# Keys and values of x and context made together in a gated cross-attention layer

## The chip, the cores and the metric

The kernel runs on the 8 cores of one Trainium2 chip. Each core computes one of the 8 batch entries by itself; the cores exchange nothing and share only the memory system. The metric is device time in microseconds of the slowest core.

## What is computed

For each batch entry, x is 256 tokens by 1024, the context likewise. The part of the reference that matters here:

```python
hidden = concatenate([context, layernorm(x)], axis=1)      # 512 tokens x 1024
q = layernorm(x) @ Wq.T                                    # 16 heads of 96
k = hidden @ Wk.T                                          # 4 heads of 96: 384 columns
v = hidden @ Wv.T                                          # 384 columns
x = x + tanh(g_xattn) * (softmax(q k^T / sqrt(96)) v) @ Wo.T
```

A feed-forward block (a squared ReLU branch of 2048, a low-rank routed branch of 512, a layernorm, a tanh gate) follows. All matrices are float32. To hold float32 accuracy, each product is made of three passes of TensorE: every operand is split into a high part (`_hi`, the float32 rounded to the engine's fp32r format) and a low part (`_lo`, the rest), and hi·hi, hi·lo and lo·hi are summed in PSUM.

## The kernel before

The program is written engine by engine with semaphores. `STEPS` (line 129), built by `steps_main`, is the order of TensorE's work; ScalarE and VectorE follow lists derived from it, after a prologue that is written out by hand for each. Every result tile of PSUM has its bank by `bank_plan` (8 banks of 128x512 float32).

The stretch of interest is the first 47 us, which makes keys and values. The weights Wk.T and Wv.T come as 8 chunks `w_kv[kc]` of 128 x 768 (384 KB each: 384 key columns, 384 value columns; "unit" kc in the code). The context comes transposed in five parts (`C_PARTS`: chunks 0, 1, 2-3, 4-5, 6-7, 128 KB a chunk). x comes as two tiles of 128 tokens (512 KB each).

- SP issues the loads in one queue: key half of chunk 0, context 0, value half of chunk 0, context 1, w1, context 2-3, w2, w3, context 4-5, w4, **x tile 0**, w5, context 6-7, w6, w7, **x tile 1**, the gate weights, then the query weights, each when its staging buffer is free (`load_unit`).
- ScalarE makes the high part of each weight chunk (`split_w`, line 550; for chunks 1 to 5, `KEYS_FIRST`, key columns and value columns apart) and of the context (`split_c`), guesses 1/sqrt(var) (`guess_rstd`, lines 585 and 587) and normalises x (`normalise`, line 597).
- GpSimd makes the low part of chunks 2 to 7 (line 742), VectorE that of chunks 0 and 1, of the context and of x (line 799), and the statistics of x (lines 915 and 826).
- TensorE takes a step `("kvA", kc)` for each chunk: context keys (line 1237; chunk 0: line 1210) as three products per key tile, weights stationary and 256 context tokens moving, in banks 0 to 2; context values (line 1246), context stationary and 384 weight columns moving, in banks 3 and 4. `("ln1T", tile, half)` (line 1136) transposes normalised x. When all eight chunks are through, x's own keys and values follow: `("vB", 0)`, three `("kB", t)`, `("vB", 1)`. A kB tile joins hi and lo of x side by side as one 512-column moving operand (line 1114) and adds one 256-column product (line 1115); the two halves of the bank are added later by VectorE (`lo_of_halves`, lines 862 and 865). A vB tile is three 384-column products a chunk (lines 1108 to 1110).
- `keep_busy` issues transposes of the identity into a spare bank (line 1127): 15 at the start, 5 and 4 within chunk 0 and 5 ahead of chunk 1 (`FILL`).

After that come the queries `("q", 0, 0)` and so on (lines 1108 to 1110 again, bank<-x_parts,w_hi), the scores and the rest. ScalarE and VectorE split each finished key and value tile into hi and lo (`kv_split`): the context's while TensorE makes the kB tiles, those of x as they finish.

Of the kernel before, what the change touches and what calls it, by code (L numbers as in the profile page):

```python
# [24 lines left out]
F32 = mybir.dt.float32  # L25
# [57 lines left out]
def steps_main():  # L83
    s = []
# [46 lines left out]
RIDERS = {("vB", 0): {4: ("ln1T", 1, 0), 6: ("ln1T", 1, 1)}, ("q", 0, 2): {2 * n + 1: ("max", 0, n // 2, n % 2) for n in range(4)},  # L131
# [50 lines left out]
def bank_plan():  # L182
    jobs = []
    for s in STEPS:
        if s == ("kvA", 0):
            jobs += [("kA", t) for t in range(HT)] + [("vA", tt) for tt in range(TT)]
        elif s[0] in ("o", "down") and s[1] == 0:
            jobs += [(s[0] + "R", tt, h) for tt in range(TT) for h in range(2)]
        elif s[0] == "pv":
            jobs += [("pv", s[1])] if s[2] == 0 else []  # L190
        elif s[0] == "fc1":
            jobs += [s[:2]] if s[2] == 0 else []
        elif s[0] not in ("kvA", "o", "oL", "down", "downL", "osplit", "lat"):
            jobs += [s]
        jobs += list(RIDERS.get(s, {}).values())
    lanes = {"kA": (0, 1, 2), "vA": (3, 4), "ln1T": (5, 6), "kB": (5, 6, 0), "vB": (7, 1),
# [44 lines left out]
KEYS_FIRST = range(U_KV + 1, U_KV + 6)  # L241
# [50 lines left out]
def layer_kernel(nc, x, ctxT, g_x, g_f, w_kv, w_q, w_o, w_fc1, w_exp, w_up, w_down, w_gate, gamma, beta, out):  # L292
    ctx = ExitStack()
    with ctx:
# [14 lines left out]
        r_x = region(16 * K)  # L309
# [3 lines left out]
        r_o = region(24 * K)  # L313

        x_parts = place("x_parts", [P, 2, KC, SEQ], F32R, r_x)
        x_hi, x_lo = x_parts[:, 0], x_parts[:, 1]
# [29 lines left out]
        c_hi = place("c_hi", [P, KC, SEQ], F32R, r_o + 8 * K)  # L346
        c_lo = place("c_lo", [P, KC, SEQ], F32R, r_o + 16 * K)
        o_hi = place("o_hi", [P, OT, SEQ], F32R, r_o)
        o_lo = place("o_lo", [P, OT, SEQ], F32R, r_o + 12 * K)
        lo_part = place("lo_part", [P, SEQ], F32, r_o + 23 * K)  # L350
# [34 lines left out]
        c_hi_done, last_c_hi, c_ready = sem("c_hi_done"), sem("last_c_hi"), sem("c_ready")  # L385
# [113 lines left out]
        def _(sp):  # L499
# [31 lines left out]
            load_x(1)  # L531
# [17 lines left out]
        def _(act):  # L549
# [57 lines left out]
            def kv_split(job, src):  # L607
                b = when_full(act, job)
                t = job[1]
                if job[0][0] == "k":  # L610

                    copy(k_hi[0:HD, t, src, :], bank[b][0:HD, 0:SEQ])
                    copy(k_hi[32 * t:32 * t + 32, 3, src, :], bank[b][HD:P, 0:SEQ]).then_inc(kv_hi, 1)
# [16 lines left out]
            split_c(3)  # L630
            split_w(4)
            split_w(5)
            guess_rstd(0)
            split_w(6)
            normalise(0, False)
            split_w(7)
            for half in range(2):
                x_split(("ln1T", 0, half), x1_hi)
            normalise(1)
            for half in range(2):  # L640
                x_split(("ln1T", 1, half), x1_hi)
# [4 lines left out]
            for t in range(HT):  # L646
                kv_split(("kA", t), 0)
            for tt in range(TT):
                kv_split(("vA", tt), 0)
# [4 lines left out]
            act.preload_act_table_set("natural_log_exp_and_others")  # L654

            for s in READ_STEPS:
# [3 lines left out]
                if kind in ("kB", "vB"):  # L660
                    kv_split(s, 1)
                elif kind == "q":
# [125 lines left out]
        def _(dve):  # L788
# [20 lines left out]
            def split_c(n):  # L809
                if n == len(C_PARTS) - 1:  # L810
                    dve.wait_ge(c_loaded[n], 16)
                    part = slice(*C_PARTS[n])
                    v_.tensor_copy(c_hi[:, part, :], c_st[:, part, :]).then_inc(last_c_hi, 1)
                    dve.wait_ge(last_c_hi, 1)
                else:
                    dve.wait_ge(c_hi_done, n + 1)
# [36 lines left out]
            halves_job = [None]  # L853

            def lo_of_halves(job, parts):

                b, _ = BANK[job]
                if halves_job[0]:
                    when_read(dve, halves_job[0])
                halves_job[0] = job  # L860
                for low, hi, r in parts:
                    op = v_.tensor_tensor(lo_part[r, :], bank[b][r, 0:SEQ], hi.bitcast(F32), ALU.subtract)
                link(op)
                for low, hi, r in parts:
                    op = v_.tensor_tensor(low, bank[b][r, SEQ:2 * SEQ], lo_part[r, :], ALU.add)  # L865
                op.then_inc(read[b], 1)

            kv_splits = [0]

            def kv_split(job, src):  # L870
                t = job[1]
# [3 lines left out]
                if job[0] == "kB":  # L875
                    r = slice(32 * t, 32 * t + 32)
                    lo_of_halves(job, ((k_lo[0:HD, t, src, :], k_hi[0:HD, t, src, :], slice(0, HD)),
                                     (k_lo[r, 3, src, :], k_hi[r, 3, src, :], slice(HD, P))))
                elif job[0] == "kA":
                    lo(k_lo[0:HD, t, src, :], bank[b][0:HD, 0:SEQ], k_hi[0:HD, t, src, :])  # L880
                    r = slice(32 * t, 32 * t + 32)
                    lo(k_lo[r, 3, src, :], bank[b][HD:P, 0:SEQ], k_hi[r, 3, src, :]).then_inc(read[b], 1)
# [23 lines left out]
            split_c(1)  # L906
            dve.wait_ge(w_hi_done, 1)
            lo(kvw_lo[:, 0, KW:KVW], w_st[:, 0, KW:KVW], kvw_hi[:, 0, KW:KVW]).then_inc(w_ready_dve, 1)
            split_w(1)
            split_c(2)  # L910
            split_c(3)
            for tt in range(TT):
# [4 lines left out]
                if tt == TT - 1:  # L917
                    for half in range(2):
                        x_split(("ln1T", 0, half), x1_hi)
                inverse(tt)  # L920
                if tt == 0:
                    split_c(4)
            for half in range(2):
                x_split(("ln1T", 1, half), x1_hi)
            for t in range(HT):
                kv_split(("kA", t), 0)
            for tt in range(TT):
                kv_split(("vA", tt), 0)
            for u in range(U_KV + 2, U_Q + RING - 1):
                split_w(u)  # L930

            waiting = None
            for s in VECTOR_STEPS:
# [3 lines left out]
                if kind in ("kB", "vB"):  # L937
                    kv_split(s, 1)
                elif kind == "q":
# [163 lines left out]
        def _(pe):  # L1103
# [36 lines left out]
            def maximum_tile(job):  # L1140
# [3 lines left out]
                if job[1:] == (0, 0, 0):  # L1144
                    pe.wait_ge(kv_hi, HT + TT + 1 + HT)
# [46 lines left out]
            for s in STEPS:  # L1192
                kind, u = s[0], unit_of(s)
                if kind == "kvA":
# [19 lines left out]
                    for part, (wp, cp) in enumerate(parts):  # L1214
                        start, stop = first and part == 0, final and part == 2
# [4 lines left out]
                        if part == 0:  # L1220
                            if C_PART[kc] == len(C_PARTS) - 1:
                                pe.wait_ge(last_c_hi, 1)
                            else:
                                pe.wait_ge(c_hi_done, C_PART[kc] + 1)
                            if U_KV + kc in KEYS_FIRST:
                                pe.wait_ge(key_cols_hi, kc)
                            else:
                                pe.wait_ge(w_hi_done, kc + 1)
# [6 lines left out]
                        for t in range(HT) if not first else ():  # L1235
                            b = BANK["kA", t][0]
                            op = mm(bank[b][:, 0:SEQ], wp[:, t * P:(t + 1) * P], cp[:, kc, :], start=start, stop=stop)
                            if stop:
                                op.then_inc(full[b], 1)
                        if part == 2:  # L1240
                            unit_split(pe, U_KV + kc)
                        elif part == 0 and U_KV + kc in KEYS_FIRST:
                            pe.wait_ge(w_hi_done, kc + 1)
                        for tt in range(TT):
                            b = BANK["vA", tt][0]
                            op = mm(bank[b][:, 0:KV * HD], cp[:, kc, tt * P:(tt + 1) * P], wp[:, KW:KVW],
                                    start=start, stop=stop)
                            if stop:
                                op.then_inc(full[b], 1)
                elif kind in ("ln1T", "ln2T"):  # L1250
                    transpose_rows(s)
                elif kind in ("kB", "vB"):

                    first_of_tile = {("vB", 0): 0, ("kB", 0): 1}.get(s)
                    if first_of_tile is not None:
                        when_read(pe, ("ln1T", first_of_tile, 0))
                    b = when_free(s)
                    for kc in range(KC):
                        wh, wl = split_slot(True, U_KV + kc), split_slot(False, U_KV + kc)
                        if first_of_tile is not None and kc == KC // 2:  # L1260
                            when_read(pe, ("ln1T", first_of_tile, 1))
                        if kind == "kB":
                            c = slice(s[1] * P, (s[1] + 1) * P)
# [176 lines left out]
```

## Time and profile before

| what | value |
|---|---|
| median of 3 timed runs | 300.67 us (299.65, 300.67, 300.68) |
| profiled execution, slowest core (core 2): its span, the only time given for it | 300.0 us |
| the other cores' spans in it | 296.0 to 298.3 us |
| TensorE busy | 287.8 us, 96% |
| ScalarE, VectorE, GpSimd busy | 57%, 53%, 69% |
| all waits of TensorE that end in a named release | 4.6 us, all before 48 us |

The span of a core runs from its first to its last instruction; the metric follows the slowest core. The busy time of TensorE counts matmuls whose ends overlap the next one's start, so the distance between the starts of consecutive matmuls is the cost of one in a stream, and not its listed duration.

### The profile page before, as it was taken

The page shows a single profiled execution, that of the slowest core. Times are in us where ns is not written, and L with a number is a line of the kernel's source. Part 1 is how long each engine was busy: PE and PEld are TensorE (multiplying, and loading weights), DVE is VectorE, ACT ScalarE, POOL GpSimd, SP SyncE. Part 2 cuts the span into 40 slices and gives each one's busy share as a digit, 9 for nine tenths or more (in the row PEclk, how much of TensorE's full clock was granted, in tenths as well). Part 3 has the DMA queues.
Part 4 walks back from the last instruction along what each step waited for, and adds up shares of the span by engine and source line. Part 5 has one row for each costly group of instructions (what it writes and reads, how often), then busy time and mean ns, then how long its engine had stood idle before and what let it go on. Part 6 is the DMA issues. An engine that isn't in the chain of part 4 may idle for free.

```text
span 300.0 us, 4235 instructions; the slowest of 8 cores (296.0 to 300.0 us)
## 1 busy us (share of the span) xinstructions
PE 287.8 (96%) x1561; PEld 246.2 (82%) x1561; DVE 159.7 (53%) x288; ACT 170.0 (57%) x283; POOL 206.7 (69%) x113
## 2 busy tenths in 40 slices
PE   7889999999999999999999999999999999999990
PEld 7778999988988988778888877898888888888780
DVE  4337339674584976876464633597666500000375
ACT  3536697457768878988651571546656544344200
POOL 0267065769787799983979323497899899998600
PEclk9999999999999999999999999999999999999997
DMA  6997015531240141352356284154756768686003
GB/s 149 281 286 264 9 51 160 172 134 45 72 141 9 63 140 40 109 188 89 93 187 168 50 271 143 26 184 140 211 151 200 203 190 228 222 205 206 12 20 120
DMA packets 13508, 42.24 MB, mean 141 GB/s; under 512 B 1840, under 2 KB 3120, under 8 KB 13488
## 3 DMA queue, kind: packets, MB, share of 16 engines
q1 hardware_dynamic: 13200, 41.98, 46.9%
q8 instruction: 12, 0.20, 0.3%
q14 instruction: 8, 0.07, 0.1%
q10 hardware_dynamic: 288, 0.00, 0.0%
HBM read 40.93 MB, written 1.05 MB: 140 GB/s over the span
## 4 chain that ended last, share of the span: by engine, by line
PE 78%; ACT 5%; DMA 4%; POOL 4%; DVE 4%; SPq 2%; issue 1%; DVEq 0%; ACTq 0%
PE bank L1108 15%; PE bank L1110 14%; PE bank L1109 14%; PE bank L1114 10%; PE bank L1115 5%; DMA kv_st<-in_w_kv 4%; PE bank L1147 2%; PE bank L1338 2%; PE bank L1352 2%; PE bank L1339 2%; PE bank L1340 2%; PE bank L1353 2%; PE bank L1354 2%; POOL p_lo L742 2%; POOL w_lo L742 2%; ACT w_hi L550 1%
## 5 line engine op out<-in xcount | busy, mean ns | idle before, releaser
L742 POOL TENSOR_TENSOR w_lo<-w_st,w_hi 128x1024 fp32r<-128x1024 f32 x57 | 138.0, 2438 | 46.4 <-ACT w_hi L550 46.4
L550 ACT ACTIVATE w_hi<-w_st 128x1024 fp32r<-128x1024 f32 x57 | 59.6, 1052 | 22.8 <-PE bank L1110 16.1
L1114 PE MATMUL bank<-x_parts,w_hi 128*128 128x512 f32 x128 | 45.8, 402 | 0.0
L1115 PE MATMUL bank<-x_parts,w_lo 128*128 128x256 f32 x128 | 35.9, 281 | 0.0
L742 POOL TENSOR_TENSOR p_lo<-t,p_hi 128x512 fp32r<-128x512 f32 x24 | 30.7, 1292 | 4.3 <-ACT p_hi L683 4.2
L1114 PEld LDWEIGHTS bank<-x_parts,w_hi 128*128 128x128 f32 x128 | 24.1, 188 | 6.1 <-POOL w_lo L742 0.3
L1108 PE MATMUL bank<-x_parts,w_hi 128*128 128x256 f32 x96 | 27.4, 286 | 0.2 <-DVE k_lo L865 0.2
L1109 PE MATMUL bank<-x_parts,w_hi 128*128 128x256 f32 x96 | 27.1, 282 | 0.0
L1110 PE MATMUL bank<-x_parts,w_lo 128*128 128x256 f32 x96 | 27.1, 282 | 0.0
L952 DVE TENSOR_REDUCE row_max<-bank 128x1 f32<-128x512 f32 x32 | 21.6, 690 | 8.6 <-PE bank L1147 8.1
L1115 PEld LDWEIGHTS bank<-x_parts,w_lo 128*128 128x128 f32 x128 | 24.2, 189 | 0.0
L799 DVE TENSOR_TENSOR extra_lo<-w_st,extra_hi 128x1024 fp32r<-128x1024 f32 x1 | 2.6, 2576 | 40.1 <-ACT extra_hi L550 40.1
L1108 PE MATMUL bank<-w_hi,h_hi 128*128 128x512 f32 x60 | 23.4, 389 | 0.0
L1110 PE MATMUL bank<-w_hi,h_lo 128*128 128x512 f32 x60 | 23.3, 389 | 0.0
L1109 PE MATMUL bank<-w_lo,h_hi 128*128 128x512 f32 x60 | 23.3, 389 | 0.0
L1108 PEld LDWEIGHTS bank<-x_parts,w_hi 128*128 128x128 f32 x96 | 18.3, 191 | 0.7 <-issue 0.5
L1109 PEld LDWEIGHTS bank<-x_parts,w_hi 128*128 128x128 f32 x96 | 18.3, 191 | 0.6
L726 ACT ACTIVATE bank<-t 128x256 f32<-128x256 f32 x16 | 6.2, 389 | 21.8 <-DVE t L1065 21.8
L1110 PEld LDWEIGHTS bank<-x_parts,w_lo 128*128 128x128 f32 x96 | 18.3, 191 | 0.0
L680 ACT ACTIVATE t<-bank 128x512 f32<-128x512 f32 x24 | 14.4, 598 | 6.4 <-PE bank L1340 6.2
L1065 DVE TENSOR_REDUCE t<-bank 128x256 f32<-128x512 f32 x16 | 11.1, 691 | 12.6 <-PE bank L1115 12.5
L550 ACT ACTIVATE q_hi<-bank 96x256 fp32r<-96x256 f32 (+1 forms) x24 | 9.1, 380 | 14.3 <-PE bank L1110 14.2
(196 smaller groups left out, 712.1 us busy)
## 6 DMA issues: line engine op xcount, KB each, us to landing
w_st<-in_w_down SPq DMA_DIRECT2D x20, 512.0 KB, 4.7
w_st<-in_w_up SPq DMA_DIRECT2D x16, 512.0 KB, 4.2
w_st<-in_w_q SPq DMA_DIRECT2D x12, 512.0 KB, 4.2
w_st<-in_w_o SPq DMA_DIRECT2D x12, 512.0 KB, 3.4
w_st<-in_w_fc SPq DMA_DIRECT2D x4, 512.0 KB, 4.0
kv_st<-in_w_kv SPq DMA_DIRECT2D x4, 384.0 KB, 13.7
w_st<-in_w_kv SPq DMA_DIRECT2D x3, 384.0 KB, 8.9
rows<-in_x SPq DMA_DIRECT2D x2, 512.0 KB, 14.6
```

What stands on the lines that cost most here:

```text
L550: copy = lambda o, i_: nc.scalar.activation(o, i_, ACT.Copy)
L680: nc.scalar.activation(t32[:, k % TRING, :], bank[b][:, :], ACT.Exp, scale=SCALE)
L726: nc.scalar.activation(bank[b][:, 0:SEQ], t32[:, n % TRING, 0:SEQ], ACT.Relu).then_inc(relu_done, 1)
L742: return nc.gpsimd.tensor_tensor(out_, x32, hi.bitcast(F32), ALU.subtract)
L952: v_.reduce_max(row_max[:, tt * GROUP + h:tt * GROUP + h + 1], bank[b][:, :], AX.X).then_inc(read[b], 1)
L1065: v_.reduce_sum(tile, bank[b][:, :].rearrange("p (a s) -> p s a", a=2), AX.X).then_inc(sum_done, 1)
L1108: mm(out_, w, m, start=first, stop=False)
L1109: mm(out_, w, ml, start=False, stop=False)
L1110: return mm(out_, wl, m, start=False, stop=final)
L1114: mm(bank_.rearrange("p (a s) -> p a s", a=2), w, parts, start=first, stop=False)
L1115: return mm(bank_[:, 0:SEQ], wl, parts[:, 0, :], start=False, stop=final)
L1147: mm(bank[b][:, :], q_hi[g % 2][0:HD, h, tt * P:(tt + 1) * P], k_hi[0:HD, g, :, :].rearrange("p c s -> p (c s)"), start=True, stop=True).t ...
```

## The change

1. x's tiles are loaded earlier: tile 0 ahead of context 1 and w1, tile 1 after w2 and ahead of w3. Nothing is added to or taken from what is loaded.
2. TensorE's order becomes: kvA 0, kvA 1, the transposes of x tile 0, kvA 2, values of tile 0 for chunks 0 to 2 (`vx`), kvA 3, the transposes of tile 1, values of tile 0 for chunk 3, keys of x for chunks 0 to 3 (`kx`, 36 products of 256 columns), values of tile 1 for chunks 0 to 3, and then `joint` for chunks 4 to 7.
3. `joint` takes one key operand of 512 columns, 256 of the context and 256 of x (`cx[:, low::2, kc, :]`), three products for each of the three key tiles, and the values of all four token tiles, three products of 384 columns each. All of a chunk's operands lie in one tensor `cx`. In the last chunk the four value tiles are finished first, one after the other, then the three key tiles.
4. The keys of context and x share banks 0 to 2 (columns 0-255 and 256-511). `kB`, `lo_of_halves` and `lo_part` are gone: ScalarE and VectorE split each key tile for both sources at once, 512 columns at a time, at the end (`KV_JOBS`), behind the first three query weights.
5. ScalarE's and VectorE's prologues are reordered for the earlier x: ScalarE's `guess_rstd(0)` stands ahead of `split_w(1)`, its `guess_rstd(1)` ahead of `split_w(3)`. The high part of the last context part moves from VectorE to ScalarE. `KEYS_FIRST` shrinks to chunks 1 to 3.
6. The filler ahead of chunk 1 grows from 5 to 12 transposes.

```diff
-FILL = {"value_hi": 5, "value_lo": 4, "chunk_1": 5}
+FILL = {"value_hi": 5, "value_lo": 4, "chunk_1": 12}
+ALONE = (0, 1, 2, 3)
+KV_JOBS = [("vB", 1), ("vB", 0), ("vA", 0), ("vA", 1)] + [("kA", t) for t in range(HT)]
...
-    for kc in range(KC):
-        s += [("kvA", kc)]
-        s += [("ln1T", 0, half) for half in range(2)] if kc == KC - 2 else []
-    s += [("vB", 0)] + [("kB", t) for t in range(HT)] + [("vB", 1)]
+    s = [("kvA", 0), ("kvA", 1), ("ln1T", 0, 0), ("ln1T", 0, 1), ("kvA", 2), ("vx", 0, (0, 1, 2)), ("kvA", 3)]
+    s += [("ln1T", 1, 0), ("ln1T", 1, 1), ("vx", 0, (3,)), ("kx", ALONE), ("vx", 1, ALONE)]
+    s += [("joint", kc) for kc in range(len(ALONE), KC)]
...
             sp.dma_start(w_st[:, 0, KW:KVW], first[:, KW:KVW]).then_inc(w_loaded[0], 16)
+            load_x(0)
             load_ctx(1)
             load_unit(1)
             load_ctx(2)
             load_unit(2)
+            load_x(1)
             load_unit(3)
             load_ctx(3)
             load_unit(4)
-            load_x(0)
             load_unit(5)
             load_ctx(4)
             load_unit(6)
             load_unit(7)
-            load_x(1)
...
             split_c(1)
+            guess_rstd(0)
             split_w(1)
+            normalise(0, False)
             split_c(2)
             split_w(2)
+            for half in range(2):
+                x_split(("ln1T", 0, half), x1_hi)
+            guess_rstd(1)
             split_w(3)
+            normalise(1, False)
             split_c(3)
...
+            x_statistics(0)
+            split_c(1)
+            inverse(0)
+            split_w(1)
+            split_c(2)
+            for half in range(2):
+                x_split(("ln1T", 0, half), x1_hi)
+            x_statistics(1)
+            inverse(1)
+            split_c(3)
...
+                    def key_tile(t, part):
+                        w, low = parts[part]
+                        both = bank[BANK["kA", t][0]][:, :].rearrange("p (c s) -> p c s", c=2)
+                        return mm(both, w[:, t * P:(t + 1) * P], cx[:, low::2, kc, :],
+                                  start=False, stop=final and part == 2)
```

## Rows read from the trace of the kernel before

**Rows 1.** Cores: span and mean granted clock of two of them.

```profile
core 1: 296.0 us, clock 0.995
core 2: 300.0 us, clock 0.994
```

**Rows 2.** TensorE's waits before 70 us: total, times, longest.

```profile
PE bank L1237 <- ACT kvw_hi L550: 1.7, 3, 0.6
...
PE bank L1246 <- ACT kvw_hi L550: 0.8, 1, 0.8
PE bank L1237 <- DVE c_lo L799: 0.4, 1, 0.4
```

**Rows 3.** Chain of work that ended last: the longest piece ahead of 47 us.

```profile
7.45 13.39 DMA kv_st<-in_w_kv
```

**Rows 4.** Timeline of TensorE, core 2: start, length, line, operands, count.

```profile
5.45 0.84 PE L1210 MATMUL bank<-c_lo,kvw_hi 128*128 128x256 f32 x3
6.08 0.56 PE L1210 MATMUL bank<-c_hi,kvw_lo 128*128 128x256 f32 x3
...
9.68 0.71 PE L1127 MATMUL bank<-ident 128*128 128x128 f32 x5
10.14 0.60 PE L1237 MATMUL bank<-c_hi,kvw_hi 128*128 128x256 f32 x3
...
13.12 0.60 PE L1237 MATMUL bank<-c_hi,kvw_hi 128*128 128x256 f32 x3 [0.61 <-ACT kvw_hi L550]
...
15.55 0.52 PE L1237 MATMUL bank<-c_hi,kvw_hi 128*128 128x256 f32 x3
15.91 0.52 PE L1246 MATMUL bank<-kvw_hi,c_hi 128*128 128x384 f32 x2
16.26 0.52 PE L1237 MATMUL bank<-c_lo,kvw_hi 128*128 128x256 f32 x3
...
26.80 1.04 PE L1136 MATMUL bank<-ident,xn 128*128 128x128 f32 x8
...
29.79 0.34 PE L1108 MATMUL bank<-kvw_hi,x_parts 128*128 128x384 f32 x1
...
34.85 0.39 PE L1114 MATMUL bank<-x_parts,kvw_hi 128*128 128x512 f32 x1
35.08 0.28 PE L1115 MATMUL bank<-x_parts,kvw_lo 128*128 128x256 f32 x1
...
47.66 0.35 PE L1108 MATMUL bank<-x_parts,w_hi 128*128 128x256 f32 x1 [0.17 <-DVE k_lo L865]
```

**Rows 5.** Timeline of TensorE, core 1: its first query matmul.

```profile
43.98 0.36 PE L1108 MATMUL bank<-x_parts,w_hi 128*128 128x256 f32 x1 [0.17 <-DVE k_lo L865]
```

**Rows 6.** Timeline of ScalarE, core 2; in brackets the idle time and its end.

```profile
9.21 0.94 ACT L550 ACTIVATE kvw_hi<-w_st 128x384 fp32r<-128x384 f32 x2 [1.03 <-DMA w_st<-in_w_kv]
...
12.45 0.94 ACT L550 ACTIVATE kvw_hi<-w_st 128x384 fp32r<-128x384 f32 x2 [1.07 <-DMA w_st<-in_w_kv]
...
17.67 0.94 ACT L550 ACTIVATE kvw_hi<-kv_st 128x384 fp32r<-128x384 f32 x2 [1.24 <-DMA kv_st<-in_w_kv]
...
21.71 0.28 ACT L585 ACTIVATE rstd<-mv,eps 128x1 f32<-128x1 f32 x1
...
23.49 1.50 ACT L597 ACTIVATE xn<-rows,shift,rstd 128x512 f32<-128x512 f32 x2
...
35.60 2.35 ACT L550 ACTIVATE k_hi<-bank 96x256 fp32r<-96x256 f32 x6
```

**Rows 7.** Timeline of VectorE, core 2.

```profile
19.65 1.29 DVE L915 BATCH_NORM_STATS2 bn<-rows 128x6 f32<-128x512 f32 x2 [2.12 <-DMA rows<-in_x]
...
51.81 0.85 DVE L799 TENSOR_TENSOR q_lo<-bank,q_hi 96x256 fp32r<-96x256 f32 x2
```

**Rows 8.** Slices near the end: PE, PEld, DVE, ACT, POOL busy, PEclk, DMA.

```profile
292.00:293.00 1.00, 0.81 (x4) 0.34 (x2) 0.63 (x2) 0.00 (x0) 0.00 (x0) 1.00 0.93 348
...
296.00:297.00 1.00, 0.00 (x0) 0.00 (x0) 1.00 (x2) 0.00 (x0) 0.00 (x0) 0.65 0.00 0
```

More of the change, by code:

```diff
@@ L129 @@
 STEPS = steps_main()
-RIDERS = {("vB", 0): {4: ("ln1T", 1, 0), 6: ("ln1T", 1, 1)}, ("q", 0, 2): {2 * n + 1: ("max", 0, n // 2, n % 2) for n in range(4)},
+RIDERS = {("q", 0, 2): {2 * n + 1: ("max", 0, n // 2, n % 2) for n in range(4)},
           ("q", 1, 0): {2 * n + 1: ("max", 0, 2 + n // 2, n % 2) for n in range(4)}, ("q", 1, 1): {2: ("maxT", 0)}}
@@ L313, in layer_kernel @@
         r_o = region(24 * K)
-        x_parts = place("x_parts", [P, 2, KC, SEQ], F32R, r_x)
-        x_hi, x_lo = x_parts[:, 0], x_parts[:, 1]
+        r_x = region(16 * K)
+        cx = place("cx", [P, 4, KC, SEQ], F32R, r_o + 8 * K)
+        c_hi, c_lo, x_hi, x_lo = (cx[:, n] for n in range(4))
+        x_parts = cx[:, 2:4]
         y = place("y", [P, TT, DIM], F32, r_x)
@@ L654, in _ @@
             act.preload_act_table_set("natural_log_exp_and_others")
+            for job in KV_JOBS:
+                kv_split(job)
             for s in READ_STEPS:
@@ L809, in split_c @@
             def split_c(n):
[L810 to L816, printed above, removed]
+                dve.wait_ge(c_hi_done, n + 1)
                 part = slice(*C_PARTS[n])
@@ L851, in x_split, with kv_split @@
                 lo(x_lo[part], bank[b][:, :].rearrange("p (k s) -> p k s", k=4), x_hi[part]).then_inc(read[b], 1)
[L853 to L866, printed above, removed]
             kv_splits = [0]
-            def kv_split(job, src):
-                t = job[1]
+            def kv_split(job):
+                t, src = job[1], int(job[0] == "vB")
                 kv_splits[0] += 1
@@ L874, in kv_split @@
                 dve.wait_ge(kv_hi, kv_splits[0])
-                if job[0] == "kB":
+                if job[0] == "kA":
+                    both = bank[b][:, :].rearrange("p (c s) -> p c s", c=2)
+                    lo(k_lo[0:HD, t, :, :], both[0:HD], k_hi[0:HD, t, :, :])
                     r = slice(32 * t, 32 * t + 32)
[L877 to L882, printed above, removed]
+                    lo(k_lo[r, 3, :, :], both[HD:P], k_hi[r, 3, :, :]).then_inc(read[b], 1)
                 else:
@@ L905, in _, with x_statistics @@
             split_c(0)
-            split_c(1)
             dve.wait_ge(w_hi_done, 1)
             lo(kvw_lo[:, 0, KW:KVW], w_st[:, 0, KW:KVW], kvw_hi[:, 0, KW:KVW]).then_inc(w_ready_dve, 1)
[L909 to L912, printed above, removed]
+            def x_statistics(tt):
                 dve.wait_ge(x_loaded[tt], 16)
@@ L1214, in _ @@
                     for part, (wp, cp) in enumerate(parts):
-                        start, stop = first and part == 0, final and part == 2
+                        start = first and part == 0
                         if first and part == 2:
@@ L1220, in _ @@
                         if part == 0:
[L1221 to L1228, printed above, removed]
+                            pe.wait_ge(c_hi_done, C_PART[kc] + 1)
+                            pe.wait_ge(w_hi_done if first else key_cols_hi, max(kc, 1))
                         elif part == 1:
@@ L1235, in _ @@
                         for t in range(HT) if not first else ():
[L1236 to L1239, printed above, removed]
+                            mm(bank[BANK["kA", t][0]][:, 0:SEQ], wp[:, t * P:(t + 1) * P], cp[:, kc, :],
+                               start=False, stop=False)
                         if part == 2:
@@ L1250, in _ @@
                 elif kind in ("ln1T", "ln2T"):
                     transpose_rows(s)
[L1252 to L1263, printed above, removed]
-                            op = column_product(bank[b][:, :], wh[:, c], wl[:, c], x_parts[:, :, kc, :],
-                                                kc == 0, kc == KC - 1)
-                        else:
-                            tok = slice(s[1] * P, (s[1] + 1) * P)
-                            op = split_product(bank[b][:, 0:KV * HD], x_hi[:, kc, tok], x_lo[:, kc, tok],
-                                               wh[:, KW:KVW], wl[:, KW:KVW], kc == 0, kc == KC - 1)
-                        if kc == KC - 1:
-                            op.then_inc(full[b], 1)
-                        rider = RIDERS.get(s, {}).get(kc)
-                        if rider:
-                            transpose_rows(rider)
```

131 lines of the change are left out of this document (81 added, 50 removed).

## The prediction

> **What bounds the kernel now.** I read the cores first. The slowest, core 2, spans 300.0 us, core 1 296.0 [rows 1]. Core 2's first query matmul starts at 47.66, core 1's at 43.98 [rows 4, 5]: from there to the end both take the same, 252.3 and 252.0 us. So the cores differ in the first 47 us only. TensorE's waits say the same: 2.9 us in the key and value stage, on weights and on the last context part [rows 2], none later. From the first query on, the kernel is TensorE's work in a row; a microsecond won ahead of it is won at the end, and nothing else in the change can pay.
>
> The chain of waits runs ahead of 47 us through one long piece, the load of a weight chunk that lands at 7.45 + 13.39 = 20.84 [rows 3]. On the timeline [rows 4] a context chunk without a stall is five products a part: three of 256 columns from 15.55 to 15.91 (0.118 each), two of 384 to 16.26 (0.173 each), three parts, 2.12 us. Seven chunks and eight transposes (0.8) are 15.6 us, and chunk 1 starts at 10.14: without stalls x's part would start at 25.8. It starts at 29.79. These **4.0 us** are all that the change can win on core 2. From 29.79 to 47.66 TensorE has no stall to speak of: 24 times 0.35 (one 512 at 0.23, one 256 at 0.118) are 8.3, 48 of 384 columns 8.3, eight transposes 0.9: 17.5 of 17.9.
>
> **TensorE's work does not change.** Before: 8 x 2.12 + 8.3 + 8.3 = 33.5. After: four lone chunks 8.5; keys of x for them 36 x 0.118 = 4.25; values of x for them 24 x 0.173 = 4.15; four joint chunks, each 9 x 0.23 + 12 x 0.173 = 4.15, so 16.6. Sum 33.5. So no gain is to be had from TensorE's work. The joint operand replaces matmuls of 256 columns by half as many of 512, at 0.23 against 2 x 0.118, which is nothing. Its two-piece pattern is of the kind line 1114 has already, at 0.23 a start [rows 4].
>
> **The loads.** Total bytes stay; the order changes. Landings before are where ScalarE's or VectorE's wait for a load ended: after 1024 KB (w1) 9.21, after 1664 KB (w2) 12.45, after 2688 KB (w4) 17.67 [rows 6], after 3200 KB (x tile 0) 19.65 [rows 7]. A tile of x so took 1.98 us. Now w1 is behind 1536 KB: 9.21 + 1.98 = 11.2 by the tile's own price, 11.8 by the line between 1024 and 1664 KB; I take 11.5. Context 2-3 and w2 follow at the old 3.24, so 14.7. x tile 1 then stands at 2688 KB: 17.67 by the old landing, 16.4 by 11.2 + 3.24 + 1.98; I take 17.05. The query loads are queued behind all of this as before.
>
> **The walk on core 2.** A key half of a weight is ready 0.47 after landing (two copies in 0.94 [rows 6]).
> - Chunk 0 ends as before at 9.68. The filler: 5 transposes took 0.46 [rows 4], 12 take 1.1, to 10.8. They lie within the wait. Without a wait the seven more would cost 0.65.
> - Chunk 1 starts at 11.5 + 0.47 = 12.0 against 10.14: **1.85 us lost**. ScalarE's guess for tile 0 is now queued ahead of this weight: tile 0 stands where w1 stood, 9.2 to 9.3, statistics 1.29 and aggregate 0.2 [rows 7], two functions of 0.28 [rows 6]: 11.4, just hidden. Each microsecond that tile 0 lands later is paid by chunk 1.
> - Chunk 1 to 14.1, transposes to 14.9 (ScalarE normalises from 12.4 for 1.50 [rows 6]). Chunk 2 at 14.7 + 0.47 = 15.2; with GpSimd's low part chasing it, it lasts what it did, 13.12 to 15.55, 2.43 [rows 4], to 17.6. Nine value products of tile 0: 19.2.
> - Chunk 3: ScalarE must first make the guess for tile 1: 17.05 + 1.29 + 0.2 + 0.6 = 19.15, then its key half, 19.6. TensorE idles 0.4. w3 itself lands about 18.5. Chunk 3 to 22.05, transposes to 22.9 (tile 1 is normalised by 21.7).
> - Now the point of the change: 0.5 + 4.25 + 2.1 = 6.9 us of x work that need no new weight, to 29.75. Meanwhile ScalarE makes chunks 4 to 7 (4 x 0.94, one context copy), to about 28 with the last weight landing near 26; GpSimd, which kept up with chunk 2 in 2.43 us, needs at most 4 x 2.43 from about 25, to 35, and chunk 7 starts only at 42. The four joint chunks have no stall: 29.75 + 16.6 = 46.35, first query at **46.4 against 47.66**.
>
> The same as a balance: of 4.4 us of stall before (4.0, and 0.4 behind it), 1.3 stay (0.3 ahead of chunk 2, 0.4 ahead of chunk 3, 0.3 in each of chunks 2 and 3 where GpSimd is chased) and 1.85 come ahead of chunk 1: 1.25 won on this core. By the early landings (11.2 and 16.4) the first query starts at 45.7, by the late one (17.67) at 47.0: a gain of 0.7 to 2.0.
>
> **The end of the stage.** Six key copies of 256 columns took 2.35 [rows 6]; at 512 columns twice that at most, 4.7, from when the first key tile is full, 1.4 before the first query: ScalarE is free at the latest 3.3 after it, where the first query tile is full at 2.9. VectorE's low part of that tile started 51.81 - 47.66 = 4.15 after it [rows 7], and its reader is the first maximum seven microseconds in. Hidden, with some 3 us in hand; if that were gone, 1 us. The wait of 0.17 for `k_lo` ahead of the first query [rows 4] falls away. Dropping `lo_of_halves` frees VectorE where nobody waits: nothing.
>
> **The sum.** The profiled execution has 300.0 us, 0.67 under the median of 300.67. The slowest core loses 1.25 by the walk; I keep 0.15 back for VectorE and GpSimd now splitting at the same time: **300.67 - 1.1 = 299.6 us**. The other cores gain less, as their old stalls are shorter, but they start from lower: core 1 has 3.7 us in hand [rows 4, 5].
>
> **Rivals.**
> - *The early loads are cheap* (0.12). If x rides along in the opening and w1 lands by 10.3, chunk 1 starts right behind the filler at 10.8, and w2 and tile 1 come as much earlier: the first query at 46.4 - 1.2 - 0.4 - 0.3 = 44.5 and 297.7. For it: a tile of 4 KB rows may be served faster than 3 KB or 1 KB rows. Against: 1.98 is the measured price.
> - *The wait only moves* (0.23). Tile 0 or w1 lands 1 us later than I take (12.45 is the old landing of 1664 KB), or tile 1 with w3: ScalarE stands in a guess with a weight at hand. Chunk 1 at 13 or chunk 3 at 21.5: first query 47.4 to 48.3, 300.5 to 301.5. For it: the order puts a tile and its statistics ahead of two weights on an in-order engine. Against: the landings above.
> - *The clock falls in the new wait* (0.10), the rival on the slow side. Between 9.68 and 12.0 TensorE has only transposes and 1.2 us of idle. The first products of chunk 0, after 15 transposes, ran 0.63 for three of 256 columns (5.45 to 6.08), 0.21 each, which is the 1.2 GHz level, against 0.118 later [rows 4]; the granted clock column shows 1.00 there, so I trust the spacing. If the clock fell before 12.0, chunk 1, the transposes and the start of chunk 2 (3.5 us of work) would run twice as long: 299.6 + 3 = 302.6. It decides from where such a gap lets the clock go. At the end TensorE stopped at 292.8 and the clock was 1.00 to 296 and 0.65 in the slice to 297 [rows 8]; the new gap is 2.3 us, transposes counted as idle, so against.
>  The Trainium skill ("TensorE: Matmul & The Clock Gate", Part 4: PE-mode transpose) says that transposes do not count as activity in the way matmuls do; by that rule the longer filler would protect nothing and this rival would be as likely as a long empty gap makes it. The trace speaks partly against: full speed came under 2 us after the first real matmul, behind 3 us of transposes.
> - *Forecast* (0.55): the first query at 45.7 to 47.0 on the slowest core, 298.7 to 300.0.
>
> **Chances and range.** A measurement here tells about 0.5% (1.5 us, so 299.17 and 302.17) from no change. Faster: a third of the forecast's case (0.18) and the cheap loads (0.12), 0.30. Slower: the clock (0.10) and 0.03 of the moved wait with both landings late. Same: 0.57. The range leaves out the ends of the first and third rival: 297.7 to 301.6.
>
> **What the profile would show.** Right: chunk 1's first matmul at 11.7 to 12.3 with an idle before it released by ScalarE's `kvw_hi`; an idle under 1 us ahead of chunk 3; none from `kx` to the first query; that query at about 46.4; about 252.2 us behind it. Wrong: a wait ahead of a joint chunk, chunk 1 past 13, matmuls of 256 columns 0.2 apart there, or a wait of the queries for `k_lo` or `q_hi`. The prediction falls most easily with the landing of tile 0.

## The result

The change made the kernel slower: 302.59 us median against 300.21, a ratio of 1.007 (95% interval 1.0046 to 1.0094). Three of the four executions took 301.98 to 302.73; the fourth took 323.11 with four cores at a mean granted clock of 0.867 to 0.957, and executions of this kind count in the medians but in no ratio, mean or count of this document. A second set of six executions gave 301.59 against 299.69, 1.0069 (1.0047 to 1.0091). The forecast was 299.6, below the kernel before, so the sign was wrong.

The cores of the changed kernel, with their spans. The slowest is core 3, in an execution that took 301.98 us.

```profile
core 1: 299.4 us, clock 0.993
core 2: 297.6 us, clock 0.993
core 3: 300.0 us, clock 0.994
...
core 6: 299.4 us, clock 0.992
```

Its TensorE, to be held against [rows 4]; lines 1204 and 1211 are the lone chunks' keys and values, 1101 the filler, 1110 the transposes, 1235 the keys of x, 1248 the joint keys, 1082 the first query.

```profile
8.69 0.94 PE L1211 MATMUL bank<-kvw_hi,cx 128*128 128x384 f32 x4 [1.58 <-ACT kvw_hi L550]
...
10.26 1.47 PE L1101 MATMUL bank<-ident 128*128 128x128 f32 x12
13.26 0.59 PE L1204 MATMUL bank<-cx,kvw_hi 128*128 128x256 f32 x3 [1.53 <-ACT kvw_hi L550]
...
15.45 1.03 PE L1110 MATMUL bank<-ident,xn 128*128 128x128 f32 x8
...
20.85 0.59 PE L1204 MATMUL bank<-cx,kvw_hi 128*128 128x256 f32 x3 [0.45 <-ACT kvw_hi L550]
...
23.27 1.04 PE L1110 MATMUL bank<-ident,xn 128*128 128x128 f32 x8
...
24.67 1.60 PE L1235 MATMUL bank<-cx,kvw_hi 128*128 128x256 f32 x12
...
31.10 0.86 PE L1248 MATMUL bank<-cx,kvw_hi 128*128 128x512 f32 x3
...
47.98 0.28 PE L1082 MATMUL bank<-cx,w_hi 128*128 128x256 f32 x1
```

ScalarE of the same core ahead of chunks 1 and 3, and then VectorE; to be held against [rows 6, 7].

```profile
7.91 0.52 ACT L550 ACTIVATE kvw_hi<-w_st 128x384 fp32r<-128x384 f32 x1 [3.61 <-DMA w_st<-in_w_kv]
10.92 0.42 ACT L550 ACTIVATE cx<-c_st 128x256 fp32r<-128x256 f32 x1 [2.49 <-DMA c_st<-in_ctxT]
12.17 0.29 ACT L585 ACTIVATE rstd<-mv,eps 128x1 f32<-128x1 f32 x1 [0.83 <-DVE mv L818]
12.50 0.20 ACT L587 ACTIVATE rstd<-rstd 128x1 f32<-128x1 f32 x1
12.61 0.92 ACT L550 ACTIVATE kvw_hi<-w_st 128x384 fp32r<-128x384 f32 x2
...
20.20 0.92 ACT L550 ACTIVATE kvw_hi<-w_st 128x384 fp32r<-128x384 f32 x2
```

```profile
10.61 1.29 DVE L887 BATCH_NORM_STATS2 bn<-rows 128x6 f32<-128x512 f32 x2 [1.59 <-DMA rows<-in_x]
...
18.21 1.28 DVE L887 BATCH_NORM_STATS2 bn<-rows 128x6 f32<-128x512 f32 x2
```

The reader is to see three things. From the first query on nothing changed: 300.0 - 47.98 = 252.0 us. From chunk 1 to the first query it goes nearly as the walk had it: 34.7 us (13.26 to 47.98) for 34.4 (12.0 to 46.4), with 0.45 of idle ahead of chunk 3 and none in the joint part. And chunk 1 starts at 13.26, where the walk had 12.0 and the kernel before 10.14; the context part that was ready at 7.8 now comes at 10.92, behind x's tile, and TensorE stands 1.58 ahead of chunk 0's values and 1.53 ahead of chunk 1.

So this profile alone, 47.98 against 47.66 before, shows a loss of 0.3 us, where 1.9 (301.59 - 299.69) to 2.4 (302.59 - 300.21) were measured. The rest of the riddle is in the profile of before.

### The profile page after: what moved, and what is told of

Read it like the earlier page. It is cut to its first block, busy times and chain, and to the rows that moved or that the text cites. A ratio compares the mean times of both kernels' runs of the same rounds, so it can differ in the third digit from the quotient of the medians.

```text
span 300.0 us, 4206 instructions; the slowest of 8 cores (297.6 to 300.0 us)
## 1 busy us (share of the span) xinstructions
PE 287.6 (96%) x1556; PEld 246.5 (82%) x1556; DVE 155.1 (52%) x275; ACT 168.7 (56%) x276; POOL 206.4 (69%) x113
## 4 chain that ended last, share of the span: by engine, by line
PE 84%; POOL 4%; DVE 3%; ACT 3%; DMA 3%; issue 1%; SPq 0%; DVEq 0%
PE bank L1082 14%; PE bank L1083 14%; PE bank L1084 14%; PE bank L1088 10%; PE bank L1089 5%; DMA rows<-in_x 3%; PE bank L1254 3%; PE bank L1248 3%; PE bank L1121 2%; PE bank L1345 2%; PE bank L1359 2%; PE bank L1347 2%; PE bank L1346 2%; PE bank L1360 2%; PE bank L1361 2%; POOL p_lo L740 2%
## 5 line engine op out<-in xcount | busy, mean ns | idle before, releaser
L1088 PE MATMUL bank<-cx,w_hi 128*128 128x512 f32 x128 | 45.8, 402 | 0.0
L1089 PE MATMUL bank<-cx,w_lo 128*128 128x256 f32 x128 | 35.9, 281 | 0.0
L1088 PEld LDWEIGHTS bank<-cx,w_hi 128*128 128x128 f32 x128 | 24.1, 188 | 6.1 <-POOL w_lo L740 0.3
L1082 PE MATMUL bank<-cx,w_hi 128*128 128x256 f32 x96 | 27.3, 285 | 0.0
L1083 PE MATMUL bank<-cx,w_hi 128*128 128x256 f32 x96 | 27.1, 283 | 0.0
L1084 PE MATMUL bank<-cx,w_lo 128*128 128x256 f32 x96 | 27.1, 282 | 0.0
L1089 PEld LDWEIGHTS bank<-cx,w_lo 128*128 128x128 f32 x128 | 24.2, 189 | 0.0
L1082 PE MATMUL bank<-w_hi,h_hi 128*128 128x512 f32 x60 | 23.3, 389 | 0.0
L1083 PE MATMUL bank<-w_lo,h_hi 128*128 128x512 f32 x60 | 23.3, 389 | 0.0
L1084 PE MATMUL bank<-w_hi,h_lo 128*128 128x512 f32 x60 | 23.3, 389 | 0.0
L1083 PEld LDWEIGHTS bank<-cx,w_hi 128*128 128x128 f32 x96 | 18.3, 191 | 0.6
L1082 PEld LDWEIGHTS bank<-cx,w_hi 128*128 128x128 f32 x96 | 18.3, 191 | 0.3
L1084 PEld LDWEIGHTS bank<-cx,w_lo 128*128 128x128 f32 x96 | 18.3, 191 | 0.0
L740 POOL TENSOR_TENSOR kvw_lo<-w_st,kvw_hi 128x384 fp32r<-128x384 f32 x4 | 4.1, 1034 | 17.2 <-ACT kvw_hi L550 17.2
```

The costliest lines, as they stand in the source:

```text
L740: return nc.gpsimd.tensor_tensor(out_, x32, hi.bitcast(F32), ALU.subtract)
L1082: mm(out_, w, m, start=first, stop=False)
L1083: mm(out_, w, ml, start=False, stop=False)
L1084: return mm(out_, wl, m, start=False, stop=final)
L1088: mm(bank_.rearrange("p (a s) -> p a s", a=2), w, parts, start=first, stop=False)
L1089: return mm(bank_[:, 0:SEQ], wl, parts[:, 0, :], start=False, stop=final)
```

## The experiments

**The kernel before once more.** No edit.

> The kernel before once more, with its own profile. Theory H (the first profile of it was a late execution: its slowest core spans 300.0 us, the timed executions' slowest cores about 298): slowest core 297 to 298.5 us, first query of the slowest core 45 to 46.2 and not 47.66, 1.0 to 1.3 us of that span's excess gone from chunk 1 to the first query. Rival I (47.66 is typical and the time contains less around the span than in the changed kernel): slowest core 299.5 us or more.

Ratio 0.9999 (0.9988 to 1.001). Its cores, and TensorE of the slowest:

```profile
core 1: 296.0 us, clock 0.997
...
core 4: 298.0 us, clock 0.992
core 5: 297.4 us, clock 0.995
```

```profile
9.35 0.61 PE L1237 MATMUL bank<-c_hi,kvw_hi 128*128 128x256 f32 x3
...
18.96 0.59 PE L1237 MATMUL bank<-c_hi,kvw_hi 128*128 128x256 f32 x3 [0.33 <-ACT kvw_hi L550]
...
22.44 0.59 PE L1237 MATMUL bank<-c_hi,kvw_hi 128*128 128x256 f32 x3 [0.88 <-ACT kvw_hi L550]
...
45.94 0.35 PE L1108 MATMUL bank<-x_parts,w_hi 128*128 128x256 f32 x1 [0.16 <-DVE k_lo L865]
```

Theory H holds. The slowest core spans 298.0 us, not 300.0; its first query is at 45.94, not 47.66. In the 81 timed executions of the kernel before whose cores are on record the time is 1.74 to 2.22 us above the span of the slowest core, so the profile from which I predicted belongs to an execution of 301.7 to 302.2 us. Of those 81 one reached that (301.80); the next took 301.15. Read on all eight cores of this profile, chunk 1 starts at 9.3 (median) and the first query comes 35.7 us later (mean, 34.3 to 36.6); on core 2 of [rows 4] it was 37.5. Of the 1.7 us by which the first query of the slowest core is earlier here, 0.8 lie ahead of chunk 1 (10.14 and 9.35).

**The changed kernel once more**, beside the next three.

> The changed kernel once more, beside the other three, to say how firmly it is slower and whether its first query matmul of the slowest core (47.98 us in its profile) is typical. Theory A (x tile 0 ahead of weight chunk 1 delays the start of chunk 1 by more than the later stalls give back): ratio 1.004 to 1.009 to the kernel before, first query of the eight cores between 45.5 and 48.5. Rival B (the first measurement was chance, the change is neutral): ratio 0.998 to 1.002.

Ratio 1.0069. Theory A's ratio holds and B falls; the first queries of its profile spread wider than expected, from 45.25 to 49.05. Over its six runs the slowest core spans 299.9 on average and the median of the eight 298.35; the kernel before in the same session 297.95 and 296.96. The median core lost 1.4 us, the slowest 2.0. In the first profile of the changed kernel against the second one of the kernel before, chunk 1 moved from 9.3 to 11.7 (medians) and the way from there to the first query shrank from 35.7 to 34.8: 2.4 lost, 0.9 given back.

**Only the loads.**

```diff
 (kernel before)
+            load_x(0)
             load_ctx(1)
             load_unit(1)
             load_ctx(2)
             load_unit(2)
+            load_x(1)
             load_unit(3)
...
-            load_x(0)
...
-            load_x(1)
```

> The kernel before with the order of loads of the changed one and nothing else. Theory A (each weight behind an x tile lands about 2 us later, and TensorE, which has nothing else to do there, waits): idle ahead of chunk 1 of 1.5 to 2.5 us, the last weight lands about 1.5 us later, first query 1 to 2 us later than before, ratio 1.003 to 1.007. Rival D (the order of loads costs nothing; the loss lies in the new order of TensorE or in the splits at the end of the stage): ratio 0.999 to 1.001.

Ratio 1.0106 (1.0084 to 1.0128), more than the whole change and more than theory A's 1.003 to 1.007; D falls. Two side effects are in it: a wait of TensorE for VectorE within chunk 0, shown below, and a fallen clock. On 14 of 48 cores (six executions) the mean granted clock was under 0.990, on none of 88 in the kernel before beside them.

**One tile at a time.** Tile 0 alone ahead of context 1, then tile 1 alone ahead of w3.

> The kernel before with only x tile 0 loaded ahead of context 1 and w1, tile 1 where it was. Theory A: the price lies with tile 0, which stands ahead of every chunk: chunk 1 starts 1.5 to 2 us later, ratio 1.003 to 1.008, two thirds or more of the loads-only loss of 1.06%. Rival K (the loss is the later arrival of the last weights, for which tile 1 counts as much): ratio 1.000 to 1.003.

> The kernel before with only x tile 1 loaded after w2 and ahead of w3. Theory A: chunk 1 and 2 as before, 1.5 to 2 us of wait ahead of chunk 3, and as later chunks waited anyway a part of it is hidden: ratio 1.002 to 1.006. Rival K: the same price as tile 0's.

Ratios 1.0078 (1.0058 to 1.0097) and 1.0047 (1.0029 to 1.0064). Tile 0 is three quarters of the loads-only loss, tile 1 not much less than half. Together they come to 0.0125 against 0.0106, which the intervals do not tell apart. The side effects are tile 0's: 13 of its 48 cores were under 0.990, none of tile 1's 40. TensorE, core 2, with tile 0 alone early:

```profile
8.41 0.60 PE L1127 MATMUL bank<-ident 128*128 128x128 f32 x4
11.51 0.59 PE L1246 MATMUL bank<-kvw_lo,c_hi 128*128 128x384 f32 x2 [2.49 <-DVE kvw_lo L799]
11.93 1.12 PE L1127 MATMUL bank<-ident 128*128 128x128 f32 x5
12.71 0.99 PE L1237 MATMUL bank<-c_hi,kvw_hi 128*128 128x256 f32 x3
```

The 2.49 us are a wait for chunk 0's own low part: VectorE's list has context 1 ahead of it, and context 1 now lands behind x. After it three products of 256 columns take 0.78 (12.71 to the next start at 13.49), twice their usual time: the granted clock was 0.54 in the slice from 12 to 13 and 0.50 in the next two.

**Only the loads, without the side effects.** As the loads-only run, with VectorE's `split_c(1)` behind chunk 0's values and 12 filler transposes.

> The kernel before with the changed order of loads, and two things of the changed kernel that keep the other engines out of the way: VectorE makes the low part of chunk 0's value columns ahead of context 1 (in the loads-only run this stood behind context 1 and held TensorE for 2.5 us), and 12 filler transposes (in the loads-only run the clock fell on 15 of 48 cores). Theory A (landings are the loss): chunk 1 starts at 11 to 12 as in the changed kernel, no core under a mean clock of 0.990, ratio 1.006 to 1.009, so that the new order of TensorE gives back 0.1 to 0.3%. Rival L (the loads-only loss was these two side effects): ratio 1.000 to 1.003.

Ratio 1.009 (1.0065 to 1.0116), one core of 48 under 0.990 where none was expected, chunk 1 at 11.5 (median). Theory A holds and L falls: the order of loads costs 0.9% without those two effects. The change's other parts, the new order of TensorE with what follows from it, give back about 0.2% of it, which the two intervals do not separate by themselves. The spans say the same: the median core loses 2.3 us here and 1.4 in the changed kernel.

**Weights ahead of the guesses.** First on ScalarE, then on ScalarE and VectorE.

```diff
 (ScalarE)                                (VectorE, second run only)
             split_c(1)                                x_statistics(0)
+            split_w(1)                                split_c(1)
             guess_rstd(0)                +            split_w(1)
-            split_w(1)                                inverse(0)
             normalise(0, False)          -            split_w(1)
...
+            split_w(3)
             guess_rstd(1)
-            split_w(3)
```

> The changed kernel with ScalarE splitting weight chunk 1 ahead of the guess for x tile 0, and chunk 3 ahead of the guess for tile 1. Theory A1 (a good part of the loss is ScalarE standing in a guess while a weight is at hand): chunk 1 starts up to 0.9 us earlier on the cores where the guess ended the wait, chunk 3 by 0.45; 0.5 to 1.3 us off the slowest core, ratio to the kernel before 1.001 to 1.005. Rival A2 (the landing of the chunk itself is the whole delay): 0.4 us at most, ratio as the changed kernel.

> The changed kernel with the weights of chunk 1 ahead of x's guess on ScalarE and ahead of x's inverse on VectorE, and chunk 3 ahead of the guess for tile 1. Theory A1 (with the guess moved on ScalarE alone the wait went to VectorE's low part; with both it is won): the idle of 0.77 inside chunk 1 is gone, 0.3 to 0.8 us less than the changed kernel, ratio 1.003 to 1.006. Rival A2 (the landing sets everything): as the changed kernel, 1.006 to 1.008.

Ratios 1.0065 (1.0047 to 1.0084) and 1.0076 (1.0058 to 1.0094): nothing won. A1 named a real wait. In the changed kernel's profile ScalarE goes from the guess to chunk 1 without idle on six cores of eight (core 3 above: 12.50, 12.61), so there the weight lay ready. But the time is not on TensorE's path for long: with the first edit TensorE waits 0.76 to 0.78 inside chunk 1 for VectorE's low part on six cores of eight, with both it waits 0.48 and 0.37 at x's transposes and at chunk 2 (core 6):

```profile
13.48 0.59 PE L1204 MATMUL bank<-cx,kvw_hi 128*128 128x256 f32 x3 [2.64 <-ACT kvw_hi L550]
...
16.32 1.36 PE L1110 MATMUL bank<-ident,xn 128*128 128x128 f32 x8 [0.48 <-ACT xn L597]
18.05 0.59 PE L1204 MATMUL bank<-cx,kvw_hi 128*128 128x256 f32 x3 [0.37 <-ACT kvw_hi L550]
```

In these two runs ScalarE splits w1 as soon as it lands, and so it does in the three above that load tile 0 early and keep ScalarE's old order. That gives the landing itself: 10.3 to 11.0 us (medians of the eight cores, five profiles) against 8.2 in the second profile of the kernel before.

**Five transposes instead of twelve.** `"chunk_1": 5` in the changed kernel.

> The changed kernel with 5 transposes ahead of chunk 1 instead of 12. Theory A: they lie inside a wait, chunk 1 starts at the same time, the idle ahead of it grows by 0.65 to about 2 us and the time stays within 0.1%. Rival C (the clock falls in a gap without them): matmuls of 256 columns 0.21 us apart after chunk 1 starts, 1 to 3 us more, ratio 1.010 to 1.017.

Ratio 1.0076 (1.0063 to 1.0089) against 1.0069. The time is as expected within the intervals, but the clock rival has some truth: the mean granted clock was under 0.990 on 6 cores of 40, against 2 of 72 in the changed kernel with its twelve transposes and 2 of 648 in the kernel before. In four of the five executions such a core was the slowest. One of the two cases of the changed kernel was profiled, in its second set: core 5, the slowest of its execution. TensorE (its starts and lengths):

```profile
9.46 1.47 PE L1101 MATMUL bank<-ident 128*128 128x128 f32 x12
13.00 0.65 PE L1204 MATMUL bank<-cx,kvw_hi 128*128 128x256 f32 x3 [2.07 <-ACT kvw_hi L550]
13.45 0.84 PE L1211 MATMUL bank<-kvw_hi,cx 128*128 128x384 f32 x2
...
16.65 1.12 PE L1110 MATMUL bank<-ident,xn 128*128 128x128 f32 x8
```

and the slices around it (busy time of PE, PEld, DVE, ACT, POOL, then PEclk and DMA):

```profile
12.00:13.00 1.00, 0.00 (x1) 0.03 (x1) 0.27 (x2) 0.67 (x2) 0.00 (x0) 1.00 0.92 302
13.00:14.00 1.00, 1.00 (x5) 1.00 (x6) 0.70 (x1) 1.00 (x3) 0.00 (x0) 0.70 1.02 325
14.00:15.00 1.00, 1.00 (x5) 1.00 (x5) 0.26 (x1) 1.00 (x2) 0.00 (x0) 0.50 0.99 302
...
16.00:17.00 1.00, 1.00 (x6) 0.90 (x6) 0.00 (x0) 0.09 (x1) 1.00 (x2) 0.60 0.99 346
17.00:18.00 1.00, 1.00 (x12) 1.00 (x10) 0.00 (x0) 0.64 (x2) 0.75 (x1) 1.00 1.07 370
```

After 2.07 us of idle the granted clock went to 0.50 for about 3 us, the 1.2 GHz level, and chunk 1 took 3.65 (13.00 to 16.65) instead of 2.19 (13.26 to 15.45): 1.5 us. The 1.53 of idle on core 3 did not do it, but the length of the idle does not decide it. With the weights first on ScalarE core 2 stood for 1.94 and fell; with the weights first on both, core 6 stood for 2.64 behind the same twelve transposes, its line is above, and did not. Their slices:

```profile
14.00:15.00 1.00, 1.00 (x6) 1.00 (x5) 0.93 (x4) 0.33 (x1) 0.00 (x0) 0.50 0.96 344
...
14.00:15.00 1.00, 1.00 (x9) 1.00 (x8) 0.96 (x3) 0.17 (x1) 0.00 (x0) 1.00 1.04 347
```

What does decide it these runs leave open.

**x's tiles later.** All with the joint operand kept and with five filler transposes: tile 0 behind w1; tile 0 behind w2 and tile 1 behind w3, with all lone chunks first; both behind context 4-5.

> The changed kernel with tile 0 loaded one place later, behind w1, with chunk 1's weights first on ScalarE and VectorE and 5 filler transposes. Theory A: chunk 1 starts at 9.1 to 10.5 as before, the waits in chunk 0's values fall back to at most 0.8, and an idle of 1 to 2 us appears ahead of the transposes or of chunk 2; ratio 1.001 to 1.005. Rival F (any x tile among the first chunks costs its full 2 us, wherever it stands): ratio 1.006 to 1.008.

> The changed kernel with x tile 0 loaded after w2 and tile 1 after w3, TensorE taking the four lone chunks first and x's transposes, values and keys for them after, 5 filler transposes, and the prologues of ScalarE and VectorE in that order. Theory A (the loss is that x tiles stand ahead of weights that TensorE has nothing to put in place of; the joint end is sound): chunk 1 starts at 9.1 to 10.5 as before, first query 44 to 45.5 on the slowest core, ratio 0.993 to 0.998. Rival E (the joint chunks or the splits at the end cost time too): ratio 1.000 or more with chunk 1 at the old time.

> As the kernel with x after w2, but both tiles behind w3 and context 4-5. Theory A: no wait of chunks 1 to 3 beyond those of the kernel before, then 1.5 to 3 us of idle ahead of tile 0's transposes, first query 1 to 2 us later than with x after w2; ratio 0.998 to 1.003. Rival G (x's place among the loads does not matter once it is behind w2): the same ratio within 0.1%.

Ratios 1.0096 (1.0077 to 1.0115), 1.0081 (1.0059 to 1.0103), 1.0152 (1.0133 to 1.0172). My theory put them at 1.001 to 1.005, 0.993 to 0.998 and 0.998 to 1.003, and it fell three times. Chunk 1 was back at 9.4 to 9.5 (medians) in all three, yet the first query was no earlier: 47.9, 46.8 and 49.1 against 46.4 in the changed kernel. With tile 0 behind w1, core 7:

```profile
9.81 0.59 PE L1204 MATMUL bank<-cx,kvw_hi 128*128 128x256 f32 x3 [0.26 <-ACT kvw_hi L550]
...
15.21 1.36 PE L1110 MATMUL bank<-ident,xn 128*128 128x128 f32 x8 [3.05 <-ACT xn L597]
16.93 0.88 PE L1204 MATMUL bank<-cx,kvw_hi 128*128 128x256 f32 x3 [0.36 <-ACT kvw_hi L550]
```

TensorE, whose order has the transposes ahead of chunk 2, waits 3.05 us for the normalised tile. The clock fell as well, and that is part of this ratio: 23 of 40 cores were under 0.990, and on core 7

```profile
18.00:19.00 1.00, 1.00 (x6) 1.00 (x5) 1.00 (x3) 0.99 (x3) 1.00 (x2) 0.50 0.99 311
```

The falls cost some 1.7 us there, by the granted clock from 17 to 21. With both tiles behind context 4-5 it is the same, 15 of 32 cores, behind waits of 1.8 to 3.7 ahead of tile 0's transposes. With x behind w2 it was one core of 48, so that run bears on the theory alone: on core 1 TensorE waits 0.67 and 0.34 at tile 1's transposes and keys, and the eight transposes of each tile take 1.36 instead of 1.03. A tile is not usable when it lands: statistics, guess, inverse, normalisation, transposes and split lie between, on three engines.

**The joint operand for the last two chunks only**, x tile 0 loaded where it was, tile 1 after w5. The values and keys of x now reach to chunk 5, whose columns lie in the second half of each transposed tile, so they have to wait for both halves.

```diff
-ALONE = (0, 1, 2, 3)
+ALONE = (0, 1, 2, 3, 4, 5)
...
-                            pe.wait_ge(x1_hi, 2 * tt + 1)
+                            pe.wait_ge(x1_hi, 2 * tt + 2)
```

> Six lone chunks, x's transposes, values and keys for them, and the joint operand for chunks 6 and 7 only; x tile 0 loaded after w4 as in the kernel before, tile 1 after w5; 5 filler transposes. Theory A (x pays only where its load stands ahead of no weight that TensorE waits for, and its preparation hides behind chunks at hand): chunks 1 to 4 start as before, first query 0.3 to 1 us earlier than before, ratio 0.996 to 1.000. Rival J (statistics, normalisation and transposes of x are exposed whenever x's products come before the last chunks): idle of 1 us or more in all around the transposes, ratio 1.002 to 1.006.

Ratio 1.0036 (1.0021 to 1.0052): rival J. Core 7, TensorE (lines 1225 and 1237 are here the values and keys of x) and VectorE:

```profile
22.33 1.18 PE L1110 MATMUL bank<-ident,xn 128*128 128x128 f32 x8
24.20 1.31 PE L1225 MATMUL bank<-kvw_hi,cx 128*128 128x384 f32 x6 [0.69 <-ACT cx L550]
...
29.20 2.42 PE L1237 MATMUL bank<-cx,kvw_hi 128*128 128x256 f32 x18 [0.74 <-ACT cx L550]
...
47.31 0.28 PE L1082 MATMUL bank<-cx,w_hi 128*128 128x256 f32 x1
```

```profile
18.04 1.29 DVE L887 BATCH_NORM_STATS2 bn<-rows 128x6 f32<-128x512 f32 x2 [1.32 <-DMA rows<-in_x]
```

Tile 0 is at hand at 18.04 and its first product starts at 24.20, 6.2 us later; two waits of 0.7 for ScalarE's split of just transposed x are what shows of it.

**The joint operand for the last chunk only**, tile 0's transposes ahead of the seventh chunk, tile 1's within the values of tile 0.

> Seven lone chunks with tile 0's transposes ahead of the seventh, tile 1's within the values of tile 0, the joint operand for the last chunk only; loads as in the kernel before but for tile 1, which stands ahead of w7. Theory A (what is left to lose once no weight waits behind x is the split of each transposed tile, 0.7 us twice in the run with the joint for the last two chunks, and here it lies behind other work; what is left to win is the wait ahead of the last chunk): no idle after the transposes, ratio 0.997 to 1.000. Rival M (the joint operand and the common split at the end cost something of their own): ratio 1.001 to 1.004 with no wait that explains it.

Ratio 1.0021 (1.0008 to 1.0034), 0.6 us: above theory A's range, and in M's without its condition, as a wait is there to explain it. One wait of 0.70 to 0.73 is left on each core, ahead of tile 1's transposes:

```profile
27.30 1.03 PE L1225 MATMUL bank<-kvw_hi,cx 128*128 128x384 f32 x5
29.05 1.36 PE L1110 MATMUL bank<-ident,xn 128*128 128x128 f32 x8 [0.72 <-ACT xn L597]
```

It is as large as the loss, so a cost of the joint operand and of the splits at the end is not shown, and neither is a gain. No version beat the kernel before; I did not find one to try that would.

## Why the prediction was wrong, step by step

- **What bounds the kernel, and where a microsecond is won:** right. 252.0 us follow the first query, before and after, and no wait.
- **TensorE's work does not change:** right within 0.3 us. From the first key of x (24.67) to the first query (47.98) are 23.3 us for work put at 23.0.
- **The stall to be won, 4.0 us, from core 2:** the first step that failed, and the larger one. Core 2 was the slowest core of an execution that was itself late. The sum took 4.4 of stall behind the start of chunk 1, 1.3 to stay, 3.1 given back. On a typical core there were about 2.6 (35.7 from chunk 1 on, less 33.1 of work) and 1.7 stayed (34.8 less 33.1), so what was given back is 0.9. The two data that should have told me were at hand: the other seven cores' spans of 296.0 to 298.3, and the span of 300.0 against timed runs at 299.65 to 300.68, which I took as 0.67 under the median and which belongs to an execution 1 to 1.5 us above it.
- **What chunk 1 loses, 1.85:** the second. On the median core it lost 2.4 (9.3 to 11.7), on the slowest 3.9 against the typical 9.3. The landing of w1 was not the fault: I had it 2.3 later than before (9.21 to 11.5), and it came 2.1 to 2.8 later. Two smaller terms were. From the start of ScalarE's split to TensorE's first product I took 0.47, while my own rows have 0.67 (12.45 to 13.12, [rows 4, 6]). And the guess was not hidden on six cores of eight; taking it away won nothing, as the wait moved to VectorE.
- **The price of a tile, 1.98:** right for the place by luck. It too was read on the late core: on the eight cores of the second profile tile 0 follows w4 by 1.2 to 1.8, 1.5 on average. At the start of the changed kernel tile 0 follows chunk 0's values by 1.3 to 2.7, 2.0 on average (16 cores).
- **Chunk 3 held by the guess for tile 1:** right in size (0.45 against 0.4), wrong in cause. VectorE's statistics of tile 1 start at 18.21 without idle before, behind its low part of tile 0, so on this core it was VectorE's own order and not the load.
- **No stall in the joint chunks; the end of the stage hidden:** right. ScalarE and VectorE took 3.65 and 4.25 us for the key tiles (core 3), within the 4.7 allowed.
- **The first query at 46.4:** that is where the median core has it, by luck. It was forecast for the slowest core, which has it at 47.98. Set against the 45.1 of the median core in the second profile of the kernel before, it is a loss of 1.3. Chunk 1 past 13, a sign of being wrong that I had named, came on one core in each profile of the changed kernel (13.26 and 13.00).
- **The rivals:** "the wait only moves", at 0.23, is nearest. Core 3 has its chunk 1 at 13 and its first query in 47.4 to 48.3; its 300.5 to 301.5 is still too low, because it stood on the same late profile. The median core, with chunk 1 at 11.7, is not that rival but the forecast on a wrong baseline. The clock rival, at 0.10, is real but rare, 2 cores of 72, and cost 1.5 us where it was profiled, not the 3 it was given. My evidence against it, the clock that held at 1.00 until 296 with TensorE stopped since 292.8 [rows 8], did not carry over: in the loads-only run the clock of core 1 was at 0.88 in the slice from 8 to 9 and at 0.50 in the next, after 1.83 us of idle.
 The Trainium skill (TensorE: Matmul & The Clock Gate, Part 4: PE-mode transpose) says that a transpose does not count as busy in the way a matmul does. The runs lean against transposes counting for nothing: seven fewer of them made the falls more frequent, 6 of 40 against 2 of 72. These are small counts, and the gap without them is also longer.

The loss then is, on the median core, +2.4 by the loads and -0.9 by the order of TensorE: 1.5 against 1.4 measured in spans, and the loads without the rest of the change cost it 2.3. On the slowest core the loss is 2.0. Why the slowest core loses more than the median one I can only argue: its chunk 1 is late by its own loads' spread (10.9 to 13.3 over the cores, before 8.8 to 9.6), and a fallen clock is on top at times.

## What to carry to other kernels

Where an in-order engine starts as soon as data comes, a load moved ahead costs its whole time at once, and it gives back only what later waits are worth on a typical execution. Before moving a load, count from its landing to the first use of what is made of it, here 6 us over three engines, and ask what the busiest engine has at hand in that time. And before a stall of the profile is taken as the prize, compare that core with the other cores and the profiled execution's span with the timed ones.

## What the hardware showed beyond that

The loads at the start are slower and more spread than later ones. The same 512 KB tile that follows the load before it by 1.2 to 1.8 us in full flow (eight cores) does so by 1.3 to 2.7 at the start (16 cores), on core 3 by 2.70 (7.91 to 10.61). The start of chunk 1 spread over 2.4 us between cores, where it had spread over 0.8 and 1.4 in the two profiles of the kernel before.

TensorE's clock can fall to 0.50 in a short gap, and the length of the gap does not tell. Behind twelve transposes it fell after 1.94 and 2.07 us of idle and held after 1.53 and 2.64; in the profiled fall it stayed down for about 3 us and cost 1.5.
